# Softmax row sums on four column groups of TensorE, with the reciprocals written back to all partitions by four exponentials

**Profile.** The page is one execution under the profiler, slowest core; times in us unless marked ns, Lnnn a source line. Parts: engine busy times, 40 slices in busy tenths (PEclk is TensorE's granted clock), DMA queues, the critical chain, the costliest instruction groups (busy, mean ns, idle before and its releaser), DMA issues.

```text
span 1064.5 us, 14433 instructions; the slowest of 8 cores (1062.9 to 1064.5 us)
## 1 busy us (share of the span) xinstructions
PE 1041.0 (98%) x5145; PEld 479.7 (45%) x5145; DVE 356.7 (34%) x544; ACT 368.4 (35%) x338; POOL 52.3 (5%) x102
## 2 busy tenths in 40 slices
PE   3999999999999999999999999999999999999998
PEld 1444444444444444444444444444445444444445
DVE  2265433333333333333333333344445210111011
ACT  3356234343443434343434344355556400000000
POOL 5000100000010000000000000001000000000000
PEclk9999999999999999999999999999999999999999
DMA  9992450202033220202520202212522186776631
GB/s 134 171 172 42 60 99 1 40 1 40 2 64 61 35 35 6 41 1 40 80 40 1 40 6 34 37 45 32 89 40 41 21 172 147 156 148 149 137 101 40
DMA packets 27923, 69.15 MB, mean 65 GB/s; under 512 B 2896, under 2 KB 11344, under 8 KB 27856
## 3 DMA queue, kind: packets, MB, share of 16 engines
q0 software_dynamic: 14112, 51.42, 30.1%
q1 hardware_dynamic: 8992, 8.43, 2.8%
q10 hardware_dynamic: 4752, 8.39, 2.1%
HBM read 111.26 MB, written 8.39 MB: 112 GB/s over the span
## 4 chain that ended last, share of the span: by engine, by line
PE 97%; DMA 2%; DVE 0%; issue 0%; POOL 0%; DVEq 0%; POOLq 0%
PE PPJ L780 19%; PE PPJ L799 16%; PE PAV L854 10%; PE P L837 10%; PE PPJ L789 10%; PE P L754 5%; PE P L911 5%; PE PPJ L754 3%; PE PPJ L911 3%; PE PAV L754 2%; PE PAV L911 2%; PE PPJ L631 2%; PE PAV L631 2%; DMA w_s<-wv 2%; PE PAV L643 1%; PE PAV L667 1%
## 5 line engine op out<-in xcount | busy, mean ns | idle before, releaser
L547 ACT ACTIVATE p_s<-P,c_s 128x1024 bf16<-128x1024 f32 x256 | 284.3, 1112 | 397.3 <-PE P L837 332.2
L780 PE MATMUL PPJ<-xn_s,w_s 128*128 128x512 bf16 x960 | 228.1, 379 | 0.0
L410 DVE TENSOR_TENSOR sum_s<-sum_s,p_s 128x1024 bf16<-128x1024 bf16 x240 | 164.7, 686 | 110.1 <-ACT p_s L547 109.5
L799 PE MATMUL PPJ<-w_s,xn_s 128*128 128x512 bf16 x768 | 179.5, 379 | 0.0
L837 PE MATMUL P<-q_s,k_s 128*128 128x512 bf16 x512 | 152.3, 379 | 0.0
L854 PE MATMUL PAV<-p_s,v_s 128*128 128x512 bf16 x512 | 151.9, 379 | 0.2 <-DVE attn_s L415 0.2
L780 PEld LDWEIGHTS PPJ<-xn_s,w_s 128*128 128x128 bf16 x960 | 93.9, 98 | 113.3
L799 PEld LDWEIGHTS PPJ<-w_s,xn_s 128*128 128x128 bf16 x768 | 75.2, 98 | 90.6
L789 PE MATMUL PPJ<-xn_s,w_s 128*128 128x512 bf16 x480 | 113.9, 379 | 0.0
L837 PEld LDWEIGHTS P<-q_s,k_s 128*128 128x128 bf16 x512 | 49.9, 98 | 60.6 <-issue 0.9
L854 PEld LDWEIGHTS PAV<-p_s,v_s 128*128 128x128 bf16 x512 | 49.7, 98 | 58.8 <-issue 1.1
(11 more groups left out here) (99 smaller groups left out, 570.7 us busy)
## 6 DMA issues: line engine op xcount, KB each, us to landing
xn_s<-x POOLq DMA_DIRECT2D x16, 512.0 KB, 43.5
w_s<-wv POOLq DMA_DIRECT2D x16, 512.0 KB, 13.9
w_s<-wk POOLq DMA_DIRECT2D x16, 512.0 KB, 7.1
w_s<-wq POOLq DMA_DIRECT2D x16, 512.0 KB, 9.7
v_s<-x SPq DMA_DIRECT2D x32, 256.0 KB, 4.6
w_s<-wb POOLq DMA_DIRECT2D x16, 512.0 KB, 6.5
w_s<-wo POOLq DMA_DIRECT2D x16, 512.0 KB, 8.0
y<-v_s ACTq DMA_DIRECT2D x31, 256.0 KB, 3.9
```

Source lines behind the costliest of these rows:

```text
L410: e.tensor_add(sumbuf(h), sumbuf(h), pbuf(g)).then_inc(s_coll, 1)
L547: e.activation(pbuf(g), PS[turn(h, t) % 2][:], AF.Exp, bias=c_s[:, 0:1], scale=SCALE).then_inc(a_turn, 1)
L780: last = e.matmul(two(out), lhsT=wk(h + 1, c), rhs=xslice(c, idx), start=(c == 0), stop=(c == NC_ - 1))
L799: last = e.matmul(out, lhsT=xtok(c, idx), rhs=wv(c), start=(c == 0), stop=(c == NC_ - 1))
```

**Starting point.**

| what | us |
|---|---|
| median of 3 runs (lowest to highest) | 1065.8 (1065.48 to 1067.15) |
| profiled execution, its time | 1066.58 |
| its span, slowest core (all cores: 1062.9 to 1064.5) | 1064.5 |
| TensorE matmuls busy | 1041.0 (98%) |
| ScalarE busy | 368.4 (35%) |
| VectorE busy | 356.7 (34%) |
| exponentials of the scores, 256 of 1112 ns | 284.3 |
| granted TensorE clock, all cores | 1.000 |

**Reference program.**

```python
def reference(x, Wq, Wk, Wv, Wo, W_base, b_base, router_W, A, Bw):   # x: 4 x 2048 x 2048
    xn = layernorm(x)
    # attention: 16 heads of 128
    q, k, v = heads(xn @ Wq.T), heads(xn @ Wk.T), heads(xn @ Wv.T)
    probs = softmax(einsum('bhqd,bhkd->bhqk', q, k) * 128 ** -0.5)
    attn = merge(einsum('bhqk,bhkd->bhqd', probs, v)) @ Wo.T
    # a linear layer with 8 experts of rank 16, the best one per token
    onehot = one_hot(argmax(xn @ router_W.T), 8)
    h = einsum('bsd,erd->bser', xn, A) * onehot[..., None]
    ffn = xn @ W_base.T + b_base + 2.0 * einsum('bser,eor->bso', h, Bw)
    return x + attn + ffn
```

**Modification.** The ones have 32 columns now, and four matmuls go to four groups of 32 partitions of one half of the P tile: groups 0 and 1 get the sums of the first 512 queries, groups 2 and 3 those of the other 512. One Ln reads 128 x 512 elements into a new tile lnr_s, in place of 128 x 1024 into rec_s; it no longer waits for the normalisation of the head before, but for the exponentials that read lnr_s last. Four exponentials of 64 x 512 elements follow: each half of the partitions of lnr_s is written to both halves of the partitions of rec_s, in the 512 columns that belong to it. a_rec counts four per head, and normalise waits for all four.

```diff
--- before.py
+++ after.py
@@ -112,6 +112,7 @@
         q_s = sb("q_s", [128, 2 * SO], BF16)
         p_s = sb("p_s", [128, NP * SO], BF16)
         sum_s = sb("sum_s", [128, 2 * SO], BF16)
+        lnr_s = sb("lnr_s", [128, 512], F32)
         rec_s = sb("rec_s", [128, SO], F32)
         aw_s = sb("aw_s", [128, NC_ * AW], BF16)
         bw_s = sb("bw_s", [ER, D], BF16)
@@ -410,7 +411,7 @@
                     e.tensor_add(sumbuf(h), sumbuf(h), pbuf(g)).then_inc(s_coll, 1)
 
             def normalise(h):
-                e.wait_ge(a_rec, h + 1)
+                e.wait_ge(a_rec, 4 * h + 4)
                 e.wait_ge(t_av, 16 * (h + 1))
                 e.tensor_mul(attn_s[:, h * SO:(h + 1) * SO], PAV[:], rec_s[:]).then_inc(s_norm, 1)
 
@@ -532,10 +533,17 @@
 
                 e.wait_ge(t_sum, h + 1)
                 if h >= 1:
+                    e.wait_ge(a_rec, 4 * h)
+                e.activation(lnr_s[:], PS[sum_turn(h) % 2][:, 0:512], AF.Ln, bias=c_s[:, 2:3]).then_inc(a_turn, 1)
+                e.wait_ge(a_turn, sum_turn(h) + 1)
+                if h >= 1:
                     e.wait_ge(s_norm, h)
-                e.activation(rec_s[:], PS[sum_turn(h) % 2][:], AF.Ln, bias=c_s[:, 2:3]).then_inc(a_turn, 1)
-                e.wait_ge(a_turn, sum_turn(h) + 1)
-                e.activation(rec_s[:], rec_s[:], AF.Exp, bias=c_s[:, 2:3], scale=-1.0).then_inc(a_rec, 1)
+
+                for s in range(2):
+                    for half in range(2):
+                        e.activation(rec_s[64 * half:64 * half + 64, s * 512:(s + 1) * 512],
+                                     lnr_s[64 * s:64 * s + 64, :], AF.Exp, bias=c_s[64 * s:64 * s + 64, 2:3],
+                                     scale=-1.0).then_inc(a_rec, 1)
 
             for h in range(H):
                 for t in range(16):
@@ -860,9 +868,11 @@
 
                 e.wait_ge(s_coll, 16 * (h + 1))
                 e.wait_ge(a_turn, sum_turn(h) - 1)
-                for s in range(2):
-                    last = e.matmul(PS[sum_turn(h) % 2][:, s * 512:(s + 1) * 512], lhsT=ones_s[:],
-                                    rhs=sumbuf(h)[:, s * 512:(s + 1) * 512], start=True, stop=True)
+                for j in range(4):
+                    s = j // 2
+                    last = e.matmul(PS[sum_turn(h) % 2][32 * j:32 * j + 32, 0:512], lhsT=ones_s[:, 0:32],
+                                    rhs=sumbuf(h)[:, s * 512:(s + 1) * 512], start=True, stop=True,
+                                    tile_position=(0, 32 * j))
                 last.then_inc(t_sum, 1)
 
             for h in range(H):
```

**Estimate beforehand.** The prediction took TensorE, busy for 98% of the span, to bound the kernel. Row sums at -0.3 us and head 15's later reciprocals at +0.9 us gave +0.6 us, so 1066.4 us, range 1064.0 to 1068.6.

**Outcome.** Run time stayed within half a per cent, up by 0.31%.

The changed kernel took 1069.43 us (median of 8 runs), the kernel before 1066.32 us in the same series; the ratio is 1.0031, with a 95% interval of 1.0020 to 1.0041, so the change makes the kernel slower by 2.1 to 4.4 us. The forecast was 1066.4 us, no change, in a range up to 1068.6. These medians are of all runs of the series; the ratio leaves disturbed runs out.

A forecast was written before the change was run, and what follows sets the result against it.

The forecast's parts named there:

- The matmuls save nothing: TensorE's row sums: four narrow matmuls take 0.37 to 0.46 us per head against 0.43, -0.3 us in the sum.
- Most heads have room. The last doesn't: ScalarE's chain per head: growing from 2.35 to 3.6 us, it costs time only in the last head, +0.9 us once.
- The last head: Head 15: multiplication by the reciprocals starts 0.9 us later, and so does the weighted sum; +0.9 us, once.
- The price of one exponential: ScalarE's reciprocals: each of the four new exponentials takes 0.70 us, within a chain of 3.6 us.
- The strongest rival named: TensorE's row sums: four column groups run one after another at 512 elements, +0.43 us x 16, 1073 us; no separate chance.

**Why the prediction was wrong.**

**The cause.** The kernel became 0.31% slower because the reciprocals of the row sums are ready 1.45 us later, 3.80 us after ScalarE starts on them instead of 2.35, and in the last four heads TensorE's next weighted sum, which overwrites the accumulator, waits for the multiplication that needs them. With ScalarE's new instructions alone the kernel took 1.0029 of the time before, with TensorE's new matmuls alone 1.0003. In the trace the loss from the row sums of head 10 to those of head 15 is 2.78 us: nothing in head 11, 0.55, 0.45 and 0.46 us in heads 12 to 14, and 1.32 us in head 15.

**The matmuls save nothing: right.** The prediction put the narrow row sums at 0.37 to 0.46 us per head against 0.43, as the overlap of the four is given back by the change of form. They took 0.435 us, of which 0.095 is the gap ahead of them; ten heads together became 0.06 us longer. The prediction read this from the kernel before, whose first stage has such matmuls. The Trainium skill, TensorEngine Tiling (Array Packing), Key Properties, says that changing the tiling mode drains TensorE and that different tiles can run in parallel. The trace agrees with both: there is a gap of 0.095 us ahead of the narrow matmuls, and four of them run within 0.40 us.

**"Most heads have room. The last doesn't": the step that failed.** The prediction let ScalarE's longer work cost something in head 15 alone. Heads 12 to 14 have too little room for it as well, and they cost 1.46 us, half of the loss. The prediction looked at the one head whose weighted sum already waited and took the rest on trust. The room was in the trace before: in head 13 the reciprocals were ready at 744.08, the multiplication started at 745.13 and ended at 746.36, and the weighted sum started at 746.59. That is 1.05 us ahead of the multiplication and 0.23 behind it. Each is shortened by a hand-over between engines, which the changed kernel shows where nothing else is waited for: 0.17 us from the last exponential to the multiplication (745.65 to 745.82), 0.14 from there to the weighted sum (747.05 to 747.19). So there was about 1.0 us of room for work that grew by 1.45, and head 13 lost 0.45 us. The heads with a value projection have steps of 3.0 us instead of 2.2 and lost nothing: with the whole change applied to the row sums of heads 0 to 10 only, the kernel took 1.0002 of the time before.

**The last head: right in kind, short in size.** The prediction had 0.9 us; it was 1.32. ScalarE's chain was put at 3.6 us and took 3.80: 0.83 from the start of the Ln to the first exponential, and 2.97 for the four. Then 0.17 us pass before the multiplication starts, at 816.34, and the prediction had nothing for them. These two make the missing 0.4 us.

**The price of one exponential.** The prediction had 0.70 us. The trace has 722 ns, and the four follow one another every 0.75 us, 2.96 to 2.97 us in all. The Trainium skill, ScalarE: Activation LUTs, What ACT_TABLE_LOAD costs, gives 280 ns + 0.833 ns per element with a pointer bias, an estimate of 706 ns for 512 elements, and an overlap of about 93 ns between neighbours. The trace is 16 ns above the first; it shows the overlap for the score exponentials (two of 1.11 us in 2.12) but not for these four.

**The range.** The sum was -0.3 us for the matmuls and +0.9 for head 15, +0.6 us in all. It lacked the 1.46 us of heads 12 to 14 and 0.4 of head 15, and the -0.3 came out as about +0.1 (0.06 us over ten heads). The strongest rival named was narrow matmuls that run one after another, +6.9 us; they ran side by side. What came true, ScalarE's longer chain in the other short heads, wasn't among the rivals.

**What to carry to other kernels.**

Narrow matmuls on column groups have to pay for their change of form first: four of them in a stream of full-width ones took 0.435 us, where two full-width ones took 0.43, and nothing was gained. A longer narrow stretch can carry it: in the first stage sixteen of 256 elements take 0.45 to 0.54 us, where one behind the other they would need an estimated 1.7 (half of 0.215 us each). When work on an engine with idle time gets longer, work out the room for every kind of step, not for the one that already waits: from when the result is ready to when it is used, plus from the end of that use to when the bounding engine comes by, less the hand-overs between engines (0.17 and 0.14 us here). A row that shows no wait can be 1 us away from one, and repeated heads with less work per step are where it runs out first.

**What the runs showed of the hardware.**

- A wait of TensorE that the profile lists is counted from the end of the last matmul's record. Behind matmuls of 512 elements, with a record of 379 ns and starts 215 ns apart, a listed wait of 0.29 us in head 13 delayed the next matmul by 0.46.
- Four exponentials of 64 x 512 behind one another didn't overlap, 0.75 us from start to start for 0.72 us each, where two score exponentials of 128 x 1024 overlap by 0.11. With that overlap the chain would be some 0.4 us shorter, an estimate. Why they don't overlap wasn't tried.
- With two exponentials more per head all eight cores' TensorE waited 3.0 to 3.3 us in head 15. On four of them the granted clock stayed at 1.00. On the other four it fell; on the slowest it was 0.50, the lower level of 1.2 GHz, from 824 to 828 us, it was back at 1.00 some 6 us after the wait, and head 15 took 2.80 us more than the longer wait accounts for. Three waits of 1.8 to 1.9 us before it, in heads 12 to 14, left the slowest core's clock at 1.00. With the change as it is, waits of 1.5 to 1.8 us in head 15 left it at 1.000 on all cores.
